# Row maxima and sums transposed first, then split and inverted; attention result summed in the tile of the inverse sums; convolution taps at other places

**Profile.** The page is one execution under the profiler, slowest core; times in us unless marked ns, Lnnn a source line. Parts: engine busy times, 40 slices in busy tenths (PEclk is TensorE's granted clock), DMA queues, the critical chain, the costliest instruction groups (busy, mean ns, idle before and its releaser), DMA issues.

```text
span 4947.6 us, 70526 instructions
## 1 busy us (share of the span) xinstructions
PE 4194.0 (85%) x17522; PEld 1494.0 (30%) x17522; DVE 3821.2 (77%) x4911; ACT 3719.8 (75%) x6655; POOL 2379.4 (48%) x3621
## 2 busy tenths in 40 slices
PE   3798788888898888889889888988988888898887
PEld 1233222332232233223323322322332332233234
DVE  7895487878888887887888788787878878787732
ACT  1221398888888888888888888888888888888842
POOL 6300005436544743654574365456437445643754
PEclk9898799999999999999999999999999999999988
DMA  5324323112121211222122121211312121121135
GB/s 208 138 116 176 92 48 65 34 28 43 27 46 27 39 35 25 48 52 40 33 35 38 24 46 27 40 33 32 67 26 46 27 39 33 25 46 26 21 143 201
DMA packets 128912, 283.50 MB, mean 57 GB/s; under 512 B 31088, under 2 KB 37744, under 8 KB 121712
## 3 DMA queue, kind: packets, MB, share of 16 engines
q1 hardware_dynamic: 128624, 280.95, 23.6%
HBM read 189.76 MB, written 91.10 MB: 57 GB/s over the span
## 4 chain that ended last, share of the span: by engine, by line
PE 39%; issue 19%; DVE 16%; ACT 10%; POOL 3%; DVEq 1%; ACTq 1%; DMA 0%; POOLq 0%; SPq 0%
PE pv_ps L1501 9%; PE bank L1469 8%; PE max_ps L1516 8%; PE s_ps L1487 7%; DVE neg_max L1270 6%; ACT max_ps L1203 5%; ACT prob L1193 3%; DVE att L1308 2%; PE bank L1451 2%; PE bank L1423 2%; DVE hid L1351 1%; PE bank L1443 1%; ACT hid L1180 1%; POOL z L1098 1%; DVE max_rest L1278 1%
## 5 line engine op out<-in xcount | busy, mean ns | idle before, releaser
L1270 DVE TENSOR_REDUCE neg_max<-max_ps 128x1 f32<-128x1024 f32 x1536 | 1868.4, 1217 | 449.2 <-PE max_ps L1516 401.4
L1193 ACT ACTIVATE prob<-s_ps 128x512 f32<-128x512 f32 x3072 | 1761.2, 614 | 527.9 <-PE s_ps L1487 480.4
L1203 ACT ACTIVATE max_ps<-max_ps,neg_max 128x1024 f32<-128x1024 f32 x1536 | 1696.1, 1104 | 86.0 <-DVE neg_max L1270 84.1
L1487 PE MATMUL s_ps<-q_st,k_st 99*128 99x512 bf16 x3072 | 1219.3, 401 | 111.1 <-ACT prob L1193 101.2
L1516 PE MATMUL max_ps<-k_st,q_st 96*128 96x512 bf16 x3072 | 981.2, 403 | 237.5 <-ACT max_ps L1203 210.4
L1501 PE MATMUL pv_ps<-prob,v_t 128*32 128x512 f32 x6144 | 877.4, 645 | 1.0 <-ACT prob L1193 1.0
L1098 POOL TENSOR_TENSOR z<-tmp 128x256 f32<-128x256 f32 x144 | 101.0, 727 | 1453.0 <-DVE tmp L1359 1451.2
L1487 PEld LDWEIGHTS s_ps<-q_st,k_st 99*128 99x128 bf16 x3072 | 302.4, 99 | 1145.8 <-ACT prob L1193 890.9
L1046 POOL TENSOR_TENSOR tmp<-hid 128x512 f32<-128x512 f32 (+1 forms) x288 | 324.6, 1180 | 592.1 <-ACT hid L1180 577.7
L1308 DVE SCALAR_TENSOR_TENSOR att<-v,w_pe,att 128x496 f32<-128x496 f32 (+3 forms) x768 | 592.0, 771 | 0.1
L1469 PE MATMUL bank<-z,w_fc 128*128 128x256 f32 (+3 forms) x2304 | 516.4, 359 | 46.9 <-DVE v L1336 24.8
(11 more groups left out here) (125 smaller groups left out, 3842.4 us busy)
## 6 DMA issues: line engine op xcount, KB each, us to landing
parts_scratch<-parts SPq DMA_DIRECT2D x48, 768.0 KB, 3.6
q_st<-parts_scratch SPq DMA_DIRECT2D x288, 128.0 KB, 6.8
k_st<-parts_scratch SPq DMA_DIRECT2D x288, 128.0 KB, 7.2
xa<-in_x SPq DMA_DIRECT2D x32, 1024.0 KB, 7.8
norm<-inv_scratch SPq DMA_DIRECT2D x384, 64.0 KB, 2.0
x_scratch<-xa SPq DMA_DIRECT2D x16, 1024.0 KB, 4.1
x<-x_scratch SPq DMA_DIRECT2D x12, 1024.0 KB, 5.5
fc_freq_scratch<-fc_f SPq DMA_DIRECT2D x3, 3072.0 KB, 9.8
```

What stands on the lines that cost most here:

```text
L1193: nc.scalar.activation(prob[c % 2][:, h, :], s_ps[i % 2][:], ACT.Exp).then_inc(prob_ready, 1)
L1203: nc.scalar.activation(max_ps[unit % 2][:], max_ps[unit % 2][:], ACT.Exp, bias=neg_max[:, odd, unit:unit + 1], accum_out=row_sum[:, odd, u ...
L1270: nc.vector.tensor_reduce(neg_max[:, odd, unit:unit + 1], max_ps[unit % 2][:], op=ALU.max, axis=AX.X, negate=True).then_inc(max_ready, 1)
L1487: nc.tensor.matmul(s_ps[i % 2][:], k_st[u][0:KS, h, P * m:P * m + P], q_st[u][0:KS, h, HALF * hf:HALF * hf + HALF], start=True, stop=True) ...
```

**Timings so far.**

| | before |
|---|---|
| median of 3 runs | 4952.44 us (4952.01 to 4958.6) |
| profiled execution, its own time | 4949.37 us |
| span of its records | 4947.6 us |
| TensorE matmul busy | 4194.0 us, 85% |
| VectorE busy | 3821.2 us, 77% |
| ScalarE busy | 3719.8 us, 75% |
| GpSimd busy | 2379.4 us, 48% |
| mean granted TensorE clock | 0.934 of full speed |

**Task.**

```python
qkv = conv1x1(x, qkv_w).reshape(b, NUM_HEADS, 2 * KEY_DIM + HEAD_DIM, n)
q, k, v = jnp.split(qkv, [KEY_DIM, 2 * KEY_DIM], axis=2)
attn = softmax(einsum('bhdn,bhdm->bhnm', q, k) * SCALE, axis=-1)
out = einsum('bhdj,bhij->bhdi', v, attn).reshape(b, c, h, w)
out = out + dwconv3x3(v.reshape(b, c, h, w), pe_w)
return conv1x1(out, proj_w)
```

**Patch.**

`rows`: the f32 maxima are transposed as they are, and VectorE makes the three bf16 parts from the transposed 16x128 tile in PSUM, with the remainders written back there. `inv`: the sums are transposed as they are, and the readout of the bank inverts them. `finish` writes its sum to `norm`, from which the projection then reads; the loads of `norm` wait for the projection and stand at another point of the DMA queue. The taps and the first step's `fc1` jobs stand at other places.

```diff
...
-CONV_AT = [[14 + 2 * t for t in range(9)], [1 + 2 * t for t in range(9)]]
+CONV_AT = [[5, 7, 13, 15, 17, 19, 25, 29, 31], [3, 5, 7, 9, 11, 13, 15, 16, 17]]
 DONE_AT = 1
-SPLIT_AT, INVERT_AT = 23, 25
 QK_AT = [[(0, 3), (3, 3)], [(0, 3), (2, 3)]]
 PROJ_AT = [[(1, 3), (2, 3)], [(1, 3), (2, 1)]]
...
 V_T_AT = [[(13, 1), (13, 3)], [(15, 0), (15, 2)]]
-FC1_AT = [[(5, 1), (5, 3), (7, 3), (8, 3), (10, 3), (11, 3)],
+FC1_AT = [[(4, 3), (5, 3), (6, 3), (8, 3), (10, 0), (11, 0)],
           [(7, 0), (7, 1), (10, 0), (10, 3), (11, 0), (11, 2)]]
 GELU_AT = [(12, 1), (12, 1)]
...
     ident = sb(st, "ident_l", [P, P])
-    ident16 = sb(st, "ident16", [P, P], BF16)
     w_qk = sb(st, "w_qk", [P, P])
     w_v = sb(st, "w_v", [P, P])
     w_pe = sb(st, "w_pe", [P, 9])
...
     k_st = [sb(st, f"k_st{u}", [P, HEADS, POS], BF16) for u in range(2)]
     neg_max = sb(st, "neg_max", [P, 2, UNITS])
     row_sum = sb(st, "row_sum", [P, 2, UNITS])
-    row_inv = sb(st, "row_inv", [P, UNITS])
-    max_rest = sb(st, "max_rest", [P, UNITS])
-    max_parts = sb(st, "max_parts", [P, 6, UNITS], BF16)
-    rows_t = sb(st, "rows_t", [3 * UNITS, P], BF16)
+    rows_t = sb(st, "rows_t", [UNITS, 3, P], BF16)
     inv_t = sb(st, "inv_t", [UNITS, P])
     prob = [sb(st, f"prob{u}", [P, HEADS, HALF]) for u in range(2)]
     v = sb(st, "v", [P, POS])
...
     max_ps = [ps(st, f"max_ps{u}", [P, POS]) for u in range(2)]
     pv_ps = ps(st, "pv_ps", [P, HALF])
     bank = ps(st, "bank", [P, HALF])
-    bank16 = bank[:].bitcast(BF16)
+    turned = bank[0:UNITS, 0:P]
     x1_buf = [t[:].rearrange("p h n -> p (h n)").bitcast(F32).rearrange("p (t n) -> p t n", t=CT)
...
     max_ready = sem(st, "max_ready")
     sum_ready = sem(st, "sum_ready")
     max_split = sem(st, "max_split")
-    inv_ready = sem(st, "inv_ready")
     rows_out = sem(st, "rows_out")
     rows_in = [sem(st, f"rows_in{h}") for h in range(2)]
     inv_out = sem(st, "inv_out")
...
                         "(h d) n -> d h n", h=HEADS)
                     sp.dma_start(q_st[u][rows], heads(qp, 0)).then_inc(stack_in, 16)
                     sp.dma_start(k_st[u][rows], heads(kp, HEADS * KEY)).then_inc(stack_in, 16)
+                if not isinstance(k, int) or k > 0:
+                    load_norm(k - 1, 0)
                 if early:
                     write_parts(k + 1, 1 - u)
                 if not isinstance(k, int) or k > 0:
                     spread(k - 1, 1 - u, 1)
+                    load_norm(k - 1, 1)
                 spread(k, u, 0)
             def spread(k, u, hf):
                 at, half = slice(HALF * hf, HALF * hf + HALF), 2 * k + hf
                 sp.wait_ge(used["rows"], half + 1)
-                sp.dma_start(rows_d[hf].rearrange("s (a n) -> (s a) n", n=P), rows_t[:]).then_inc(rows_out, 16)
+                sp.dma_start(rows_d[hf].rearrange("s (a n) -> a s n", n=P), rows_t[:]).then_inc(rows_out, 16)
                 sp.wait_ge(rows_out, 16 * half + 16)
                 sp.dma_start(q_st[u][KQ:KS, :, at],
                              rows_d[hf].rearrange("s (h n) -> s h n", h=HEADS)).then_inc(rows_in[hf], 16)
                 sp.wait_ge(used["inv"], half + 1)
                 sp.dma_start(inv_d[hf].rearrange("(a n) -> a n", n=P), inv_t[:]).then_inc(inv_out, 16)
+
+            def load_norm(k, hf):
+
+                at, half = slice(HALF * hf, HALF * hf + HALF), 2 * k + hf
+
+                wait_from(sp, full["proj"], half - 1)
                 sp.wait_ge(inv_out, 16 * half + 16)
-
-                wait_from(sp, norm_step, 2 * half - 2)
                 for h in range(HEADS):
                     sp.dma_start(norm[HD * h:HD * h + HD, at],
                                  inv_d[hf, HALF * h:HALF * h + HALF].partition_broadcast(HD)).then_inc(norm_in[hf], 16)
...
                 item(first + N_IMG - 1, 1, layer < LAYERS - 1)
                 if layer < LAYERS - 1:
                     v_weights(layer + 1)
+            load_norm(IMAGES - 1, 0)
             spread(IMAGES - 1, 1, 1)
+            load_norm(IMAGES - 1, 1)
             for hf in range(2):
                 sp.wait_ge(rows_in[hf], 16 * IMAGES)
                 sp.wait_ge(norm_in[hf], 16 * HEADS * IMAGES)
...
                             half, odd = 2 * j + hf + ahead, (hf + ahead) % 2
                             if unit == 0:
-                                wait_from(act, inv_ready, half - 1)
+                                wait_from(act, full["inv"], half - 1)
                             act.wait_ge(max_ready, UNITS * half + (unit + 1))
                             nc.scalar.activation(max_ps[unit % 2][:], max_ps[unit % 2][:], ACT.Exp,
                                                  bias=neg_max[:, odd, unit:unit + 1],
...
         @block.vector
         def _(dve):
-            nc.vector.memset(max_parts[:], 0.0)
             dve.wait_ge(consts_in, 16)
-            nc.vector.tensor_copy(ident16[:], ident[:]).then_inc(const_ready, 1)
+            nc.vector.nop().then_inc(const_ready, 1)
             def split(j, n, second):
...
                 dve.wait_ge(norm_step, 2 * half + 1)
                 dve.wait_ge(conv_taps, 9 * half + 9)
-                nc.vector.tensor_tensor(flat[:, at], flat[:, at], norm[:, at], ALU.add).then_inc(norm_step, 1)
+                nc.vector.tensor_tensor(norm[:, at], flat[:, at], norm[:, at], ALU.add).then_inc(norm_step, 1)
             def maximum(half, odd, unit):
                 dve.wait_ge(max_full, UNITS * half + (unit + 1))
                 nc.vector.tensor_reduce(neg_max[:, odd, unit:unit + 1], max_ps[unit % 2][:], op=ALU.max,
                                         axis=AX.X, negate=True).then_inc(max_ready, 1)
-
-            def split_maxima(half, odd):
-
-                dve.wait_ge(max_ready, UNITS * half + UNITS)
-                nc.vector.tensor_copy(max_parts[:, 0, :], neg_max[:, odd]).then_inc(max_split, 1)
-                dve.wait_ge(max_split, 4 * half + 1)
-                nc.vector.tensor_tensor(max_rest[:], neg_max[:, odd], max_parts[:, 0, :],
-                                        ALU.subtract).then_inc(max_split, 1)
-                dve.wait_ge(max_split, 4 * half + 2)
-                nc.vector.tensor_copy(max_parts[:, 1, :], max_rest[:]).then_inc(max_split, 1)
-                dve.wait_ge(max_split, 4 * half + 3)
-                nc.vector.tensor_tensor(max_parts[:, 2, :], max_rest[:], max_parts[:, 1, :],
-                                        ALU.subtract).then_inc(max_split, 1)
-
-            def invert_sums(half, odd):
-                dve.wait_ge(sum_ready, UNITS * half + UNITS)
-
-                wait_from(dve, full["inv"], half)
-                nc.vector.reciprocal(row_inv[:], row_sum[:, odd]).then_inc(inv_ready, 1)
             def conv(j, hf, n):
...
                     dve.wait_ge(pe_w_in, 16 * (j // N_IMG) + 16)
                     dve.wait_ge(used["v"], 2 * j + 2)
-                    wait_from(dve, full["proj"], 2 * j)
+                    wait_from(dve, norm_step, 4 * j)
                     nc.vector.tensor_scalar(dst, src, w, None, ALU.mult).then_inc(conv_taps, 1)
                 else:
                     dve.wait_ge(conv_taps, 18 * j + (9 * hf + n))
...
                     last = nc.vector.tensor_copy(v_t[(s + 1) % 2][:, 4 * n:4 * n + 4, :],
                                                  bank[:].rearrange("p (m c) -> p m c", m=4))
                 elif kind == "rows":
-                    last = nc.vector.tensor_copy(rows_t[:], bank16[0:3 * UNITS, 0:P])
+
+                    nc.vector.tensor_copy(rows_t[:, 0, :], turned).then_inc(max_split, 1)
+                    dve.wait_ge(max_split, 3 * c + 1)
+                    nc.vector.tensor_tensor(turned, turned, rows_t[:, 0, :], ALU.subtract).then_inc(max_split, 1)
+                    dve.wait_ge(max_split, 3 * c + 2)
+                    nc.vector.tensor_copy(rows_t[:, 1, :], turned).then_inc(max_split, 1)
+                    dve.wait_ge(max_split, 3 * c + 3)
+                    last = nc.vector.tensor_tensor(rows_t[:, 2, :], turned, rows_t[:, 1, :], ALU.subtract)
                 elif kind == "inv":
-                    last = nc.vector.tensor_copy(inv_t[:], bank[0:UNITS, 0:P])
+                    last = nc.vector.reciprocal(inv_t[:], turned)
                 elif kind == "proj":
                     image = state[:, (j - 1) % N_IMG, at] if isinstance(j, int) else \
                         state[:, bass.ds((j - 1) % N_IMG, 1), at].rearrange("p o n -> p (o n)")
...
                         ahead, unit = unit_at(place) or (0, 0)
                         if ahead and (prep if hf + ahead > 1 else attn):
                             maximum(2 * j + hf + ahead, (hf + ahead) % 2, unit)
-                        if prep if hf else attn:
-                            if place == SPLIT_AT:
-                                split_maxima(2 * j + 1 + hf, 1 - hf)
-                            if place == INVERT_AT:
-                                invert_sums(2 * j + 1 + hf, 1 - hf)
```

(11 more changed lines are left out.)

**Outcome.** Change in run time: +4.0%.

The changed kernel takes 5151.7 us (median of 4 runs, 5147.04 to 5159.28) where the kernel before took 4952.23: the ratio is 1.0402, with a 95% interval of 1.0384 to 1.042. The forecast was 4932 us and at most 5020, so it missed the direction and the range. The profiled execution took 5151.52 us, its span is 5149.7 us.

The account below looks back on a forecast made before the run. In the attention steps no engine is full (TensorE busy 870 us of 1000, ScalarE 851); the loss is largely order. Terms net about 0.8 us saved a pair, 20 us over 24 pairs: 4932 us, between 4850 and 5020.

Parts of the forecast that it names:

- The durations: Bank readouts on VectorE: four operations on the transposed rows about 1.3 us, inversion of 128 elements a partition about 1.05 us.
- nearly level sum of VectorE's work: VectorE's total for split, inversion and copies stays nearly level, 2.4 us a half before and after.
- The gain: Split ahead of the rows job leaves and no longer holds v_t's copy: about 1 us a pair saved.
- slower outcome: Longer bank hold, 1.9 us, two thirds paid over 96 halves: 120 us, less some 50 for the split; 5020 us, chance 0.39.
- The loss behind the inversion: Bank held about 1.9 us longer a half; 0.3 to 1 us lost in each of the other three halves.
- The clock: TensorE's granted clock: the prediction has no term for it.
- The taps: Taps no longer standing beside rows, inv and split: 1 to 3 us saved a pair of steps.

**Why the prediction was wrong.**

The main cause of the slowdown of 4.0%: TensorE stands idle behind jobs in the one shared PSUM bank. The transposed rows are now split by four dependent operations and the transposed sums inverted while they occupy the bank, and at three places of each pair of steps another bank job follows with little or no work between them that does not need this bank. With the same operations but those jobs moved one or two places later, behind matmuls that do not need it, the kernel took 4986.44 us for 5151.7. TensorE's waits for the inverted sums fell from 127.1 to 15.7 us, and all its waits for the bank from 337.5 to 242.2 us, where the kernel before has 243.2.

- *The durations.* The prediction took about 1.3 us for the four operations and 1.05 us for the inversion of 128 elements a partition. Measured: 279, 287, 278 and 278 ns with 0.1 us of gaps, 1.22 us, and 0.935 us. Right, as was a nearly level sum of VectorE's work (211.8 us before, 197.5 after).
- *The gain.* It put about 1 us a pair on the split that no longer holds v_t's copy back. Measured 1.94 us in the last two chunks of the first step. Right in kind, double in size. Its slower outcome took some 50 us over the run for the same thing, which is 2 us a pair, so the two sums did not agree with each other. The terms of the forecast, each at the middle of its range, give 1.05 us a pair and not 0.8, which changes little.
- *The loss behind the inversion*, put at "0.3 to 1 us lost in each of the other three halves" (a pair of steps has four halves): this is the step that failed. It counted two halves of four in which a job follows right behind the inversion; with the new places there are three, and its sum took three all the same. The chunks of these three jobs (a chunk is the work on four heads) were longer by 2.63, 2.45 and 2.93 us. Against a kernel with the same new places but split and inversion as before, which leaves out what the places alone do, they were longer by 1.64, 2.93 and 2.35 us. The estimate reckoned that only part of the hold would be paid. But the delays add up. From the start of the rows' transposition to fc1 in the second step it was 3.35 us before and 4.57 after, at the mean: the four operations delay the inv job, which waits 0.61 us for the rows (58.5 us over 96), the readout takes 0.67 us more than the copy did, and fc1 waits 2.16 us for it (101.7 us over 47).
- *The clock*, which its sum put at nothing: TensorE's idling was followed by a lower granted clock. In one pair two fc1 matmuls took 2.07 us at 0.50 where they took 1.12 before; over 24 pairs they took 1.43 us at the mean. That is also why shortening one operation gave more than its length: with a multiplication of 0.269 us in place of the inversion the kernel took 5039.28 us, 4.99 us a pair less for 2 us of work removed. TensorE was busy for 2.57 us a pair less with the same matmuls and idle for 2.42 less, and the lower clock level fell by 5.9 us a pair. The lower level does not explain the times alone: with split and inversion as before and the new places it lasted 560.2 us, less than the 655.8 of the kernel before, and the kernel was 0.71% slower.
- *The taps*, put at 1 to 3 us saved: wrong in sign. With split and inversion as before and the new places, the kernel took 0.71% more (0.55 to 0.88), of which the sum in the tile of inverse sums explains 0.13% (-0.01 to 0.27) when it is done alone. Taps and fc1 jobs were moved together there, so that the taps are the cause is read from the timeline and not shown by a run. Three chunks carry it in the change. In the first step (+1.60 us) a tap stands ahead of a row maximum; ScalarE waits for the maximum, and TensorE for ScalarE. In the second step (+1.28) the second projection waits for the readout of the first, which has a tap and a maximum ahead of it. The copies of v come later behind taps at neighbouring places (+1.38). In the timeline, the first of these, from the projection's first job to its readout, before and then after:

```profile
2339.90 1.02 PE L1443 MATMUL bank<-att,w_proj 128*128 128x512 f32 x2
...
2340.54 1.21 DVE L1270 TENSOR_REDUCE neg_max<-max_ps 128x1 f32<-128x1024 f32 x1
...
2341.67 0.67 DVE L1348 TENSOR_TENSOR state<-state,bank 128x512 f32 x1
```

```profile
2423.00 1.02 PE L1427 MATMUL bank<-norm,w_proj 128*128 128x512 f32 x2
...
2424.23 1.32 DVE L1288 TENSOR_SCALAR att<-v,w_pe 128x512 f32<-128x512 f32 x1
...
2425.48 1.20 DVE L1272 TENSOR_REDUCE neg_max<-max_ps 128x1 f32<-128x1024 f32 x1
...
2426.61 0.67 DVE L1338 TENSOR_TENSOR state<-state,bank 128x512 f32 x1
2426.72 1.09 ACT L1206 ACTIVATE max_ps<-max_ps,neg_max 128x1024 f32<-128x1024 f32 x1 [1.50 <-DVE neg_max L1272]
...
2427.98 0.60 PE L1500 MATMUL max_ps<-k_st,q_st 96*128 96x512 bf16 x2 [1.48 <-ACT max_ps L1206]
```

  The readout started 1.77 us behind the start of the job in the kernel before and starts 3.61 us behind it in the changed one: the tap now stands ahead of the maximum and of the readout. ScalarE waits 1.50 us for the maximum, and TensorE 1.48 us for ScalarE.
- *The slower outcome* was named with its mechanism, the longer hold of the bank paid in most halves, at 5020 us. The mechanism was the one that came, with 5151.7 us; its size was put at two thirds of the 1.9 us of the hold for each half, while against the kernel with the same places the operations cost 1.64 to 2.93 us in each of three halves and saved 1.61 in the fourth.
- The parts do not add. The new operations with the old places cost 1.80%, the new places with the old operations 0.71%, both together 4.02%; the new places put a third job, fc1 of the first step, right behind the inversion, and its chunk alone is +2.63 us with both, +0.99 with the places only and -0.82 with the operations only.

**What to carry to other kernels.**

Count what a shared PSUM tile is held for, from the transposition to the last read of it, and look at which job comes next in it: work moved into the readout is free for VectorE's total and still stops TensorE. Put the jobs that follow a long readout behind matmuls that need another bank; one place can be worth more than the operation. Price a wait of TensorE by its length and by what the clock does after it.

**What the runs showed of the hardware.**

- The inversion grows with elements along a partition: 240 ns for 16 and 354 for 32 (both from SBUF) and 935 for 128 (from PSUM), while a multiplication of the same 16x128 tile took 269. The Trainium skill says in "VectorE: DVE Perf Modes", section "First, the fixed hardware budget", that the reciprocal is done by iterative division with a repeat count of 8. That fits the higher cost of an element here than in a multiplication, 935 against 269 ns; no run shows the steps inside.
- A wait of 1.76 us behind a readout of PSUM was followed by a granted clock of 0.50. Of the 24 fc1 jobs at this spot 15 ran in part at the lower level, and none in the kernel before or with those jobs moved later. A second case is fc2 behind the copies of v: with 1.86 us of idle time the 12 matmuls took 4.27 us at a mean of 0.65, and in the kernel before, 2.86 us at 1.00 behind 1.13 us. The windows, with length, busy of PE, PEld, DVE, ACT and POOL with counts, clock, DMA share and GB/s, after and then before (a score product that starts at the end of the window makes the 13th):

```profile
2571.35:2573.21 1.86, 0.00 (x0) 0.00 (x0) 1.81 (x3) 1.85 (x3) 0.00 (x0) 1.00 0.00 0
2573.21:2577.48 4.27, 4.27 (x13) 3.34 (x14) 0.00 (x0) 4.24 (x5) 0.00 (x0) 0.65 0.00 0
```

```profile
2482.26:2485.12 2.86, 2.86 (x13) 2.45 (x14) 0.00 (x0) 2.84 (x4) 0.00 (x0) 1.00 0.00 0
```

  The Trainium skill, in "TensorE: Matmul & The Clock Gate", section "Loop structure matters more than you think", counts a copy out of PSUM as no break of the array's warmth, in a loop whose next matmuls follow immediately. Here they need the same bank and do not follow immediately, and the clock fell.
- Small operations of VectorE from SBUF varied beside GpSimd, those with a PSUM operand did not. The split's subtraction before, and that of the change, with min/median/max in ns:

```profile
L1278 DVE TENSOR_TENSOR max_rest<-neg_max,max_parts x96: 174/176/917, 608.8 to 4708.6; 128x16 f32<-128x16 f32 x96
```

```profile
L1328 DVE TENSOR_TENSOR bank<-bank,rows_t x96: 286/287/288, 610.4 to 4909.2; 16x128 f32<-16x128 f32 x96
```

  In the kernel before, 28 of the 96 subtractions overlapped no instruction of GpSimd and took 174 to 176 ns; each of the 46 slow ones (over 1.3 times the shortest) overlapped one. The split's first cast varied too (165 to 1137 ns), the inversion of 128x16 in SBUF did not (235 to 249). The Trainium skill says in "GPSIMD Engine Reference", section "Specifications", that GpSimd shares its SBUF interfaces with VectorE and contends with VectorE's instructions in a two-port mode or with two SBUF inputs. That fits the subtraction. The cast has one SBUF input, and no run shows in which mode it ran; no run here took GpSimd away.
